# The first keys, values and maxima of an attention layer, loaded and made within the last tile of the layer before

**Profile.** The page is one execution under the profiler, slowest core; times in us unless marked ns, Lnnn a source line. Parts: engine busy times, 40 slices in busy tenths (PEclk is TensorE's granted clock), DMA queues, the critical chain, the costliest instruction groups (busy, mean ns, idle before and its releaser), DMA issues. The chain is left out here.

```text
span 4612.5 us, 78966 instructions
## 1 busy us (share of the span) xinstructions
PE 4354.9 (94%) x24064; PEld 3103.5 (67%) x24064; DVE 3792.9 (82%) x7231; ACT 3344.9 (73%) x5828; POOL 3674.1 (80%) x3475
## 2 busy tenths in 40 slices
PE   5899999999999999999999799999999999999998
PEld 3555556565656565655555488887888788878887
DVE  4899999999999999999999477777777677777775
ACT  5888898989888988898988255555555555555555
POOL 4898989899989989898989277777777677767776
PEclk7899999999999999999999799999999999999999
DMA  2011111111111111111110400022001300040000
GB/s 84 15 45 39 44 40 43 39 46 39 46 38 46 39 46 36 48 34 50 34 50 23 145 20 21 22 77 68 22 15 34 110 21 22 22 123 18 18 21 19
DMA packets 139379, 198.12 MB, mean 43 GB/s; under 512 B 18459, under 2 KB 106501, under 8 KB 138757
## 3 DMA queue, kind: packets, MB, share of 16 engines
q1 hardware_dynamic: 139012, 193.76, 13.3%
HBM read 114.02 MB, written 79.69 MB: 42 GB/s over the span
## 5 line engine op out<-in xcount | busy, mean ns | idle before, releaser
L1292 POOL TENSOR_TENSOR pl<-probs,ph 128x512 fp32r<-128x512 f32 x1024 | 1321.2, 1291 | 572.7 <-ACT probs L1508 289.4
L748 POOL TENSOR_TENSOR dec<-dt,rates 128x384 f32<-128x384 f32 x1536 | 1514.6, 1018 | 240.1 <-ACT dt L634 184.5
L1506 ACT ACTIVATE ph<-ps_s 128x512 fp32r<-128x512 f32 x1024 | 614.9, 601 | 813.2 <-PE ps_s L1388 803.3
L1519 DVE TENSOR_REDUCE part_max<-ps_m 128x1 f32<-128x512 f32 x1024 | 688.9, 688 | 355.9 <-PE ps_m L1371 352.4
L1397 PE MATMUL ps_o<-ph,vh 128*128 128x512 f32 x2048 | 810.0, 396 | 0.1
L1397 PE MATMUL ps_o<-ph,vl 128*128 128x512 f32 x2048 | 806.9, 394 | 0.0
L1547 DVE TENSOR_TENSOR ps_a<-probs,ps_a 128x512 f32<-128x512 f32 x992 | 682.0, 688 | 48.1 <-ACT probs L1508 40.6
L1405 PE MATMUL ps_o<-pl,vh 128*128 128x512 f32 x2048 | 635.5, 391 | 0.0
L1508 ACT ACTIVATE probs<-ps_s 128x512 f32<-128x512 f32 x1024 | 608.6, 594 | 0.0
L906 DVE SCALAR_TENSOR_TENSOR psS<-u,bc,psS 128x384 f32<-128x384 f32 x1024 | 596.9, 610 | 1.2
L915 DVE SCALAR_TENSOR_TENSOR y_tok<-psS,bc,y_tok 128x384 f32<-128x384 f32 x960 | 552.0, 604 | 4.5
(11 more groups left out here) (168 smaller groups left out, 7517.8 us busy)
## 6 DMA issues: line engine op xcount, KB each, us to landing
values_d<-hid SPq DMA_DIRECT2D x64, 512.0 KB, 4.3
xf<-in_x_dram SPq DMA_DIRECT2D x128, 128.0 KB
xb<-in_x_dram SPq DMA_DIRECT2D x128, 128.0 KB
residual_d<-xb SPq DMA_DIRECT2D x32, 512.0 KB, 2.7
vh<-values_d SPq DMA_DIRECT2D x32, 512.0 KB, 6.5
vl<-values_d SPq DMA_DIRECT2D x32, 512.0 KB, 8.4
res<-residual_d SPq DMA_DIRECT2D x32, 512.0 KB, 3.4
out_dram<-res SPq DMA_DIRECT2D x128, 128.0 KB
```

The lines of the kernel that those rows point to most:

```text
L748: last = nc.gpsimd.tensor_tensor(dec[:, q % RING, j - 1, :], dt[:, par, d, token_of(d, j), :], rates[:, d, n, :], ALU.mult)
L1292: nc.gpsimd.tensor_tensor(pl[:, m % DEPTH, :], probs[:, m % DEPTH, :], ph[:, m % DEPTH, :].bitcast(F32), ALU.subtract).then_inc(pl_ok, 1)
L1506: nc.scalar.activation(ph[:, m % DEPTH, :], ps_s[m % 2][:, :], ACT.Exp).then_inc(ph_ok, 1)
L1519: nc.vector.tensor_reduce(part_max[:, qt, kc:kc + 1], ps_m[r % 2][:, :], AX.X, ALU.max).then_inc(max_out, 1)
```

**Timings so far.**

| | before |
|---|---|
| median of 3 runs | 4612.71 us (4612.49 to 4617.48) |
| profiled execution, its own time | 4614.35 us |
| its span | 4612.5 us |
| busy in the span: PE, DVE | 4354.9 us (94%), 3792.9 us (82%) |
| busy in the span: ACT, POOL | 3344.9 us (73%), 3674.1 us (80%) |
| queue q1, share of 16 DMA engines | 13.3% |

**Computes.**

```python
x = layer0(x)                       # norm, scan, convolution, out_W, norm2, fuse_W1, fuse_W2
f = xf @ Wf + bf                    # keys,    32 wide
g = xf @ Wg + bg                    # queries, 32 wide
hh = xf @ Wh + bh                   # values, 256 wide
scores = jnp.einsum('bnd,bmd->bnm', g, f)
attn = jax.nn.softmax(scores, axis=-1)
o = jnp.einsum('bnm,bmc->bnc', attn, hh)
out = gamma * (o @ Wo + bo) + xf
```

**Modification.** Layer 1's SBUF tensors for keys, values, the keys of the maxima, the first queries and the partial maxima are allocated before both layers. Layer 0's tensors of front and states are placed over them. The transfers that fill them for the first image, the first chunk's 32 products and maxima, and the fill of the constant rows of the keys move into the last tile's iterations of layer 0. The products go through the three psF banks, in groups ahead of the steps that the two lists name. The diff, cut to its core (`NO_IMAGE` and the tensors of layer 1 that the new ones replace are gone):

```diff
+def spread_out(counts):
+    first, here = 0, {}
+    for step, n in counts:
+        here[step] = range(first, first + n)
+        first += n
+    assert first == PER_IMAGE * T
+    return here
+
+EARLY_PE = spread_out([("yt0", 3), ("yt1", 3), ("yt2", 3), ("out0", 3), ("out1", 2), ("h2t0", 4), ("w10", 2), ("w11", 3),
+                       ("w12", 3), ("w13", 3), ("w20", 3)])
+EARLY_DVE = spread_out([("yt0", 3), ("yt1", 3), ("yt2", 3), ("out0", 3), ("out1", 2), ("ln2_rstd", 4), ("w20", 14)])
@@ layer0: tensors are placed over layer 1's @@
-        in_w = sb("in_w", [P, KB, 2 * INNER])
+        def over(name, other, words, shape):
+            return nc.alloc_sbuf_tensor_at(name, [P] + shape, F32, offset=keep["place"][other] + 4 * words)
+        in_w = over("in_w", "keys_max", 0, [KB, 2 * INNER])
...
-        rates = sb("rates", [P, 2, STATES, INNER])
+        rates = over("rates", "values_high", 0, [2, STATES, INNER])
...
-        u = sb("u", [P, 2, T, INNER])
+        u = over("u", "keys", 0, [2, T, INNER])
@@ layer0, sync @@
+            def load_next_maxima():
+                sp.wait_ge(front_full, front_job(TILES - 1, "z2"))
+                sp.wait_ge(fg_stored, 96 * PER_IMAGE)
+                sp.dma_start(keep["queries"][0:SPLIT, :].bitcast(F32), g_d[0]).then_inc(keep["queries_loaded"], 16)
+                for j in range(PER_IMAGE):
+                    sp.dma_start(keep["keys_max"][0:SPLIT, j, :].bitcast(F32), f_d[j]).then_inc(keep["part_loaded"][j], 16)
+
+            def load_next_values():
+                sp.wait_ge(state_ok, TILE_OPS * TILES)
+                sp.wait_ge(arg_ok, CHAINS * TILES)
+                sp.wait_ge(front_full, front_job(TILES - 1, "pw2"))
+                sp.wait_ge(v_stored, 32 * PER_IMAGE)
+                for j in range(PER_IMAGE):
+                    sp.dma_start(keep["keys"][0:SPLIT, j, :].bitcast(F32), f_d[j]).then_inc(keep["kv_loaded"][j], 16)
+                    for name, c0 in (("values_high", 0), ("values_low", C)):
+                        sp.dma_start(keep[name][:, j * T:j * T + T, :].bitcast(F32), v_d[j, :, :, c0:c0 + C]).then_inc(keep["kv_loaded"][j], 16)
...
+                if part == "tail":
+                    load_next_maxima()
+                if part == "back":
+                    load_next_values()
                 if part in ("all", "tail", "back"):
                     sp.wait_ge(back_dve, emptied(g, "w21")[1])
@@ layer0, tensor @@
+            def early_max(r):
+                if r == 0:
+                    pe.wait_ge(keep["queries_loaded"], 16)
+                if r < PER_IMAGE:
+                    pe.wait_ge(keep["part_loaded"][r], 16)
+                if r < FRONT_BANKS:
+                    pe.wait_ge(front_out, front_job(TILES - 1, "pw2"))
+                else:
+                    pe.wait_ge(early_out, r - FRONT_BANKS + 1)
+                qt, j = r // PER_IMAGE, r % PER_IMAGE
+                pe.matmul(psF[r % FRONT_BANKS][:, :], keep["queries"][0:SPLIT, qt * P:(qt + 1) * P],
+                          keep["keys_max"][0:SPLIT, j, :], start=True, stop=True).then_inc(early_full, 1)
+
             def body(k, par, part):
                 for step, tile, at in steps(PE_ORDER, k, part):
+                    if part == "back":
+                        for r in EARLY_PE.get(step, []):
+                            early_max(r)
@@ layer0, gpsimd @@
             iterations(body)
+            pool.wait_ge(acc_ok, CHAINS * TILES)
+            pool.wait_ge(state_ok, TILE_OPS * TILES)
+            pool.wait_ge(front_full, front_job(TILES - 1, "pw2"))
+            nc.gpsimd.memset(keep["keys"][96:P, :, :].bitcast(F32), 0.0).then_inc(keep["const_ok"], 1)
+            pool.wait_ge(keep["const_ok"], 1)
+            nc.gpsimd.memset(keep["keys"][96:98, :, :].bitcast(F32), 1.0).then_inc(keep["const_ok"], 1)
@@ layer0, vector @@
+            def early_reduce(r):
+                dve.wait_ge(early_full, r + 1)
+                qt, j = r // PER_IMAGE, r % PER_IMAGE
+                nc.vector.tensor_reduce(keep["part_max"][:, qt, j:j + 1], psF[r % FRONT_BANKS][:, :], AX.X,
+                                        ALU.max).then_inc(early_out, 1)
+
             def body(k, par, part):
                 for step, tile, at in steps(DVE_ORDER, k, part):
+                    if part == "back":
+                        for r in EARLY_DVE.get(step, []):
+                            early_reduce(r)
@@ layer1, sync @@
-            load_queries(0, 0)
-            for j in range(PER_IMAGE):
-                sp.dma_start(f_max[0:SPLIT, j, :].bitcast(F32), f_d[j]).then_inc(part_loaded[j], 16)
             load_queries(1, 1)
-            for j in range(PER_IMAGE):
-                load_keys_values(0, j)
             load_res(0, 0)
@@ layer1, tensor @@
-            for r in range(KEYS):
-                scores_max(0, 0, 0, r, NO_IMAGE)
+            pe.sem_inc(max_full, KEYS)
             spread_max(0)
-            pe.wait_ge(const_ok, 3)
@@ layer1, vector @@
-            dve.sem_inc(max_out, 2)
+            dve.sem_inc(max_out, KEYS + 2)
...
-            for r in range(KEYS):
-                reduce_max(0, r)
             dve.wait_ge(const_ok, 3)
             shift_parts(0)
```

More of the change, by code:

```diff
@@ L221, in layer0 @@
         ident, ones = keep["ident"], keep["ones"]
-        in_w = sb("in_w", [P, KB, 2 * INNER])
-        xproj_w = sb("xproj_w", [P, KB, P])
-        dt_w = sb("dt_w", [P, INNER])
-        pw_w = sb("pw_w", [P, CB, INNER])
+        def over(name, other, words, shape):
+            return nc.alloc_sbuf_tensor_at(name, [P] + shape, F32, offset=keep["place"][other] + 4 * words)
+        in_w = over("in_w", "keys_max", 0, [KB, 2 * INNER])
+        xproj_w = over("xproj_w", "values_high", 7680, [KB, P])
+        dt_w = over("dt_w", "values_low", 6144, [INNER])
+        pw_w = over("pw_w", "values_low", 7040, [CB, INNER])
         out_w = sb("out_w", [P, CB, C])
@@ L231, in layer0 @@
         value_w = sb("value_w", [P, KB, C])
-        conv_w = sb("conv_w", [P, CB, 9, CK])
+        conv_w = over("conv_w", "keys", 3072, [CB, 9, CK])
         eye = sb("eye", [P, CK])
@@ L257, in layer0 @@
         res_bc = keep["res_bc"]
-        xf = sb("xf", [P, T + 1, C])
+        xf = over("xf", "keys_max", 2816, [T + 1, C])
         stats1 = sb("stats1", [P, T + 1, 6])
@@ L263, in layer0 @@
         shift1 = sb("shift1", [P, T + 1, 1])
-        xnt = sb("xnt", [P, KB, 2, TOK // 2 + W])
+        xnt = over("xnt", "keys_max", 1536, [KB, 2, TOK // 2 + W])
         xp = sb("xp", [P, 2, CB, ROWS + 2, W + 2])
-        proj_sb = sb("proj_sb", [P, TOK])
-        bc = sb("bc", [P, 2, T, 2, 2 * STATES])
+        proj_sb = over("proj_sb", "values_low", 6528, [TOK])
+        bc = over("bc", "values_high", 7936, [2, T, 2, 2 * STATES])
         bcm = sb("bcm", [P, 2, 2, 2, STATES])
         direct = sb("direct", [P, 2, 2, 2, 1])
-        dt = sb("dt", [P, 2, 2, T, INNER])
-        x_win = sb("x_win", [P, T, INNER])
-        u = sb("u", [P, 2, T, INNER])
+        dt = over("dt", "values_low", 0, [2, 2, T, INNER])
+        x_win = over("x_win", "values_high", 6144, [T, INNER])
+        u = over("u", "keys", 0, [2, T, INNER])
         q_sb = sb("q_sb", [P, CB, TOK])
@@ L353, in layer0 @@
         conv_begun = sem("conv_begun")
+        early_full = sem("early_full")
+        early_out = sem("early_out")
         def steps(order, k, part):
@@ L1180 @@
 AHEAD = 2
-NO_IMAGE = "first"
 DEPTH = 4
@@ L1203, in layer1 @@
         ident, ones, gamma_sb = keep["ident"], keep["ones"], keep["gamma"]
[L1204 to L1208, removed]
+        f_max, f_st, vh, vl = keep["keys_max"], keep["keys"], keep["values_high"], keep["values_low"]
+        gq = [keep["queries"], sb("gq1", [P, TOK], F32R)]
         probs = sb("probs", [P, DEPTH, TOK])
@@ L1211, in layer1 @@
         pl = sb("pl", [P, DEPTH, TOK], F32R)
-        part_max = sb("part_max", [P, QT, PER_IMAGE])
+        part_max = keep["part_max"]
         shift_hl = sb("shift_hl", [P, QT, P])
@@ L1223, in layer1 @@
         ps_t = ps("ps_t")
-        const_ok = sem("const_ok")
+        const_ok = keep["const_ok"]
         fmax_loaded = sem("fmax_loaded")
-        part_loaded = [sem(f"part_loaded{j}") for j in range(PER_IMAGE)]
-        kv_loaded = [sem(f"kv_loaded{j}") for j in range(PER_IMAGE)]
-        g_loaded = [sem(f"g_loaded{i}") for i in range(2)]
+        kv_loaded = keep["kv_loaded"]
+        g_loaded = [keep["queries_loaded"], sem("g_loaded1")]
         res_loaded = [sem(f"res_loaded{i}") for i in range(2)]
@@ L1276, in _ @@
         def _(pool):
-            nc.gpsimd.memset(f_st[96:P, :, :].bitcast(F32), 0.0).then_inc(const_ok, 1)
-            pool.wait_ge(const_ok, 1)
             nc.gpsimd.memset(shift_hl[:, :, :], 0.0).then_inc(const_ok, 1)
-            pool.wait_ge(const_ok, 2)
-            nc.gpsimd.memset(f_st[96:98, :, :].bitcast(F32), 1.0).then_inc(const_ok, 1)
             pool.sem_inc(pl_ok, DEPTH)
@@ L1364, in scores_max @@
```

(20 more changed lines are left out.)

**Forecast.** The prediction took one serial chain of TensorE and VectorE to bound the stretch between the layers. Removing it and adding work in the last back gave 4612.7 - 29.5 + 7 = about 4590 us, between 4584 and 4600.

**Effect.** The edit hardly moved the run time (-0.49%).

The kernel with the change took 4590.56 us (median of 5 runs, 4585.69 to 4598.76), before 4612.71 us; the ratio is 0.9951, with a 95% interval of 0.994 to 0.9962. That is 22 us less. The profiled execution took 4591.3 us, its span was 4589.5 us.

A forecast was written before the change was run, and what follows sets the result against it.

The forecast's parts named there:

- between the layers only one chain runs: Between the layers: the other engines stand still while TensorE and VectorE make the first chunk's 32 maxima, products 0.80 us apart.
- the chain of 32 products and maxima is removed: Layer 1's start: only a short GpSimd fill stays, so the reduction of the parts starts at about 2611.3, 29.5 us less.
- the transfers start when the last tile's states are done: Last tile of layer 0: key and value transfers, some 30 us of issuing, start near 2555, through before the residual store at 2597.73.
- 17 products in line: Last tile's back: products ahead of yt1, yt2, out1, w11, w12 and w13 stand in line, about 5 us added.
- four maxima: Last tile's back: four maxima of 0.69 us come before the reciprocal of norm2, about 2.4 us more.
- the slow start at half clock: First chunk of layer 1: its half-clock start, until about 2649 before, moves along and is no gain.

**Why the prediction was right in the sum, and where it missed.**

The forecast was 4590 us, 22.6 us less than before; measured were 4590.56 us and 22.15 us less. The main cause of the gain is that the wait between the layers is gone: from the last tile's end to the first attention scores the change takes 6.9 us, before 36.8 us. But keeping that gain took two things at once, and the prediction counted only one. That the sum came within half a microsecond is in part luck. The interval of the ratio allows a gain of 17.5 to 27.7 us, the sum put the cost in the last back 1.5 us too high, and the stages by themselves (29.9 us less between the layers, 5.5 us more in the back) give 24.4 us.

**Forecast: between the layers only one chain runs; the chain of 32 products and maxima is removed, 29.5 us less.** The size was right: the stretch between the layers is 29.86 us shorter. That only one chain runs there was wrong, and it is the step that missed. The 32 maxima were the longer of two chains that ran side by side at the start of the attention layer. The other was SyncE's queue: 24 transfers of keys and values, and behind them the residual of the first chunk, which GpSimd needs after its first five subtractions. In the kernel before, that residual was issued at 2643.91, 3 us after the last maximum and 0.5 us after the first scores, and GpSimd waited only 0.42 us for it, so the list of waits hardly pointed at it:

```profile
2643.42 1.19 PE L1388 MATMUL ps_s<-gq,f_st 128*128 128x512 f32 x2 [0.84 <-issue]
...
2643.91 2.52 SPq L1318 DMA_DIRECT2D res<-residual_d  x2
...
2654.47 0.74 POOL L1297 TENSOR_TENSOR res<-res,res_bc 128x256 f32<-128x256 f32 x1 [0.42 <-DMA res<-residual_d]
```

With the maxima moved alone, GpSimd stood 21 us for it and every engine behind it, and the kernel took 4615.06 us, 0.9999 of before. With the transfers moved alone, the maxima kept their pace of 0.79 us each, and it took 4612.24 us, 0.9991. With both moved the gain is there, 0.9951; and with only the maxima moved, but the residual issued ahead of the keys and values, most of it, 4597.43 us, 0.9964.

**Forecast: the transfers start when the last tile's states are done and should be through before the last residual store.** So they were: the last was issued at 2593.81, the store at 2608.67, and the yt steps of the last back took 2.7 us each in a run that had the transfers but no products there, as in the kernel before. The prediction treated the transfers only as something that must do no harm in their new place. That moving them, or at least the residual that stood behind them, is a condition of the whole gain was not seen. Had the change left them at the start of the attention layer, the same sum with 5 us for the first block of keys would have given about 4595 us; measured were 4615.06. As an estimate from the runs, of the 24.5 us between the run with only the maxima moved and the change, some 17 belong to the residual's place in the queue and the other 7 to the wait for the first block of keys, of which 5.3 to 6.0 us stand in the stretch between the layers.

**Forecast: 17 products in line, 5 us, and four maxima, 2.4 us: 7 us in the last back.** In the two profiles the back grew by 2.55 us only, from 52.46 to 55.01. That understates the cost: in the two runs with a back free of products it took 49.4 and 49.5 us. The 2.9 us by which before's profile is longer lie in the wait ahead of the first yt step (4.0 us against 2.4 in the run that only laid the tensors in their new places, at a clock of 0.70 from 2554 to 2559 against 1.00 from 2560 to 2566) and between norm2's reciprocal and w2's first sum (20.4 us against 19.1, at 0.74 from 2573 to 2593 against 0.83 from 2577 to 2597). Against the backs free of products the cost is 5.5 us. Its parts by VectorE's steps, against that same run: the steps of yt1 and yt2 3.39 us each in place of 2.70, so 0.7 us each for three products of 0.24, as forecast; out1 0.46 us; the four maxima 1.92 us, put at 2.4; the stretch from norm2's reciprocal to w2's first sum 1.7 us, where the nine products of w11, w12 and w13 were put at 2.9. So the forecast 7 us was 1.5 us too much, and the one profile happened to show less still. The starts of the yt0 and yt1 steps on VectorE in the run with only the places changed (timeline):

```profile
2562.83 0.69 DVE L891 TENSOR_TENSOR y_ch<-psB,q_sb 128x512 f32<-128x512 f32 x1 [2.45 <-PE psB L559]
2565.53 0.69 DVE L891 TENSOR_TENSOR y_ch<-psB,q_sb 128x512 f32<-128x512 f32 x1 [2.00 <-PE psB L559]
```

and in the change, where three maxima fill the wait between them (0.90 in place of 2.00 us):

```profile
2565.03 0.69 DVE L904 TENSOR_TENSOR y_ch<-psB,q_sb 128x512 f32<-128x512 f32 x1 [0.65 <-PE psB L563]
2565.64 1.88 DVE L1014 TENSOR_REDUCE part_max<-psF 128x1 f32<-128x512 f32 x3
2568.42 0.69 DVE L904 TENSOR_TENSOR y_ch<-psB,q_sb 128x512 f32<-128x512 f32 x1 [0.90 <-PE psB L563]
```

**Forecast: the slow start at half clock moves along and is no gain.** So it did: the first chunk took 58.0 us, before 57.3, and the granted clock in its first microseconds was 0.50 in both (2625 to 2630 in the change, 2644 to 2649 before).

**What was not in the sum** is what the clock does elsewhere. The profiled run of the change reached the end of tile 30, the last but one of the first layer, 8.4 us later than before's profile and gained 4.1 us back in the attention layer. Neither is an effect of the change that could be shown: with the tensors in their new places and nothing else moved the ratio was 1.0 (0.9991 to 1.0009), and in the profile of the change the lateness grows over tiles whose granted clock is 0.98 and not 1.00. Nor is it shown that the places have no part in it: all six traces with the new places are 5.0 to 8.5 us late at that point, against the one trace of before. Which tiles lose time to the clock, some 1.5 us each, differs in part from trace to trace. The Trainium skill, "TensorE: Matmul & The Clock Gate", section "Part 1: The HAM clock gate", says that the monitor which sets the clock runs freely and is not reset when a kernel starts; such differences would fit that, but no run here tests it. Single times of this kernel spread by 11 us, half of the gain: of 27 runs of before, the fastest took 4609.72 us at a mean granted clock of 0.981, the slowest 4620.79 us at 0.978.

**What to carry to other kernels.**

Where an engine's chain is moved off a start-up stretch, look for what ran beside it and ends at the same moment: here a transfer issued 0.5 us after the first scores looked like a follower and was the end of a second chain, as long as the first, and moving either alone gave nothing that could be measured (0.9999 and 0.9991 of before). Read a queue that issues in order by what stands last in it and who needs it first; one issue moved ahead of 24 was worth about 17 us. The Trainium skill, "Perfetto Trace Analysis", section "Optimization Strategy", says that interleaving stretches with different most-contended engines may improve the time; the run agrees, 22 us for work put into a serial back where its cost was 5.5 us.

**What the runs showed of the hardware.**

- SyncE's issues took longer once many transfers were under way: the issue of a 192 KB key transfer took 0.42 to 0.66 us for the first blocks and 1.7 to 2.6 us from the second, third or fourth block on, by the run (2.08 for the second in the change at 2566.31, 2.59 for the last in the run with late transfers at 2646.30). A residual of 512 KB that lands in 3.3 us otherwise was there only 10 us after its issue behind the 24 transfers.
- The 9.5 MB of transfers at a DMA share of 1.05 to 1.10 beside a back or a chunk cost neither anything measurable: yt steps of 2.68 to 2.70 us with and without them, a first chunk of 56.8 us with them and 58.0 us in the change.
- A round trip of TensorE and VectorE over two banks kept its 1.58 us for two products at half clock (0.50) with 300 GB/s of transfers beside it and with none.
